# Rounding and rests of the linear layer's weights: other engines, another order of the first products

## What was changed

VectorE rounds the first weight half in place of ScalarE, and ScalarE still rounds the second. GpSimd computes both rests, after the first pair of inverse deviations, in place of VectorE. In `first_linear` the four products of rounded rows and rounded weights come first, then the four of the rows' rests, then the two with the first weight rest, then the transposition of tile 2, then the two with the second weight rest, which now close the banks. For tiles 2 to 7 the order stays.

```diff
--- before.py
+++ after.py
@@ -138,7 +138,8 @@
         warm_ready = sem("warm_ready")
         half_ready = sem("half_ready")
         ones_ready = sem("ones_ready")
-        wl_hi_ready = sem("wl_hi_ready")
+        wl_hi_dve = sem("wl_hi_dve")
+        wl_hi_act = sem("wl_hi_act")
         wl_lo_ready = sem("wl_lo_ready")
         wa_sums = sem("wa_sums")
         wa_spread = sem("wa_spread")
@@ -246,7 +247,15 @@
                     pool.sem_inc(pool_passed)
                 pool.tensor_tensor(mi_b[:, t, :], mi_b[:, t, :], b_bc, ALU.add).then_inc(mi_b_ready, 1)
 
-            for n in range(PAIRS):
+            def weight_rest(k):
+                pool.wait_ge(wl_hi_dve if k == 0 else wl_hi_act, 1)
+                pool.tensor_tensor(wl_lo[:, k, :], wl_raw[:, k, :], wl_hi[:, k, :].bitcast(F32),
+                                   ALU.subtract).then_inc(wl_lo_ready, 1)
+
+            norm1_scale(0)
+            for k in range(K):
+                weight_rest(k)
+            for n in range(1, PAIRS):
                 norm1_scale(n)
             for t in range(T):
                 add_bias(t)
@@ -316,9 +325,8 @@
 
             def weight_round(k):
                 act.wait_ge(w_loaded[k], 16)
-                act.copy(wl_hi[:, k, :], wl_raw[:, k, :]).then_inc(wl_hi_ready, 1)
-
-            weight_round(0)
+                act.copy(wl_hi[:, k, :], wl_raw[:, k, :]).then_inc(wl_hi_act, 1)
+
             hi1(0)
             hi1(1)
             weight_round(1)
@@ -477,19 +485,17 @@
                 dve.scalar_tensor_tensor(mj_lo[:, t, :], lin_bank[t % LIN_BANKS][:, D:2 * D], rstd[:, 0, t:t + 1],
                                          mj_hi[:, t, 0:D].bitcast(F32), ALU.mult, ALU.subtract).then_inc(lin_read, 1)
 
-            def weight_rest(k):
-                dve.wait_ge(wl_hi_ready, k + 1)
-                dve.tensor_tensor(wl_lo[:, k, :], wl_raw[:, k, :], wl_hi[:, k, :].bitcast(F32),
-                                  ALU.subtract).then_inc(wl_lo_ready, 1)
+            def weight_round(k):
+                dve.wait_ge(w_loaded[k], 16)
+                dve.tensor_copy(wl_hi[:, k, :], wl_raw[:, k, :]).then_inc(wl_hi_dve, 1)
 
             dve.wait_ge(x_loaded[0], 16)
             stats1((0, 1))
             center1(0)
             center1(1)
-            weight_rest(0)
+            weight_round(0)
             lo1(0)
             lo1(1)
-            weight_rest(1)
             dve.wait_ge(x_loaded[1], 16)
             stats1((2,))
             center1(2)
@@ -694,16 +700,15 @@
 
                 nc.tensor.matmul(lin_bank[t % LIN_BANKS], hT_hi[:, f, P * t:P * t + P], wl_hi[:, f, :], start=f == 0, stop=False)
 
-            def linear_weight_rest(t, f):
-
-                nc.tensor.matmul(lin_bank[t % LIN_BANKS], hT_hi[:, f, P * t:P * t + P], wl_lo[:, f, :], start=False, stop=False)
-
-            def linear_rows_rest(t):
-
-                rows = slice(P * t, P * t + P)
-                pe.wait_ge(h_lo_ready, t + 1)
-                products(lin_bank[t % LIN_BANKS], [(hT_lo[:, f, rows], wl_hi[:, f, :]) for f in range(K)],
-                         first=False).then_inc(lin_done, 1)
+            def linear_weight_rest(t, f, last=False):
+
+                return nc.tensor.matmul(lin_bank[t % LIN_BANKS], hT_hi[:, f, P * t:P * t + P], wl_lo[:, f, :], start=False,
+                                        stop=last)
+
+            def linear_rows_rest(t, f, last=False):
+
+                return nc.tensor.matmul(lin_bank[t % LIN_BANKS], hT_lo[:, f, P * t:P * t + P], wl_hi[:, f, :], start=False,
+                                        stop=last)
 
             def linear(t):
 
@@ -717,27 +722,32 @@
 
                 for f in range(K):
                     linear_weight_rest(t, f)
-                linear_rows_rest(t)
+                pe.wait_ge(h_lo_ready, t + 1)
+                for f in range(K):
+                    ins = linear_rows_rest(t, f, last=f == K - 1)
+                ins.then_inc(lin_done, 1)
 
             def first_linear():
 
                 for t in range(2):
                     pe.wait_ge(h_hi_ready, t + 1)
                     if t == 0:
-                        pe.wait_ge(wl_hi_ready, 1)
+                        pe.wait_ge(wl_hi_dve, 1)
                     linear_rounded(t, 0)
+                pe.wait_ge(wl_hi_act, 1)
+                for t in range(2):
+                    linear_rounded(t, 1)
+                for t in range(2):
+                    pe.wait_ge(h_lo_ready, t + 1)
+                    for f in range(K):
+                        linear_rows_rest(t, f)
                 pe.wait_ge(wl_lo_ready, 1)
-                linear_weight_rest(0, 0)
-                linear_weight_rest(1, 0)
-                pe.wait_ge(wl_hi_ready, K)
-                linear_rounded(0, 1)
-                linear_rounded(1, 1)
+                for t in range(2):
+                    linear_weight_rest(t, 0)
+                transpose1(2)
                 pe.wait_ge(wl_lo_ready, K)
-                linear_weight_rest(0, 1)
-                linear_rows_rest(0)
-                transpose1(2)
-                linear_weight_rest(1, 1)
-                linear_rows_rest(1)
+                for t in range(2):
+                    linear_weight_rest(t, 1, last=True).then_inc(lin_done, 1)
 
             def neighbours(t, between=None):
```

## What the kernel has to compute

```python
h = jnp.maximum(_layernorm(x, axis=-1), 0.0)
x = x + _L0_gnn_ref(h, adj, W, b)
h = jnp.maximum(_layernorm(x, axis=-1), 0.0)
x = x + _L1_gnn_ref(h, adj, W1, a)

def _L0_gnn_ref(x, adj, W, b):
    Wi, Wj = (W[:, :Din], W[:, Din:])
    mi = jnp.einsum('bkd,od->bko', x, Wi)
    mj = jnp.einsum('bkd,od->bko', x, Wj)
    a = adj.astype(x.dtype)
    deg = a.sum(axis=1)
    return deg[None, :, None] * (mi + b) + jnp.einsum('ij,bjo->bio', a, mj)
...
```

## Where the time went without the edit

| what | us |
|---|---|
| time, median of 2 runs | 73.35 (73.34 to 73.37) |
| the profiled execution's own time | 72.97 |
| its span, slowest core | 71.1 |
| spans of the 8 cores | 70.3 to 71.1 |
| PE busy in the span | 64.9 (91%) |

### Its profile

The page is one execution under the profiler, slowest core; times in us unless marked ns, Lnnn a source line. Parts: engine busy times, 40 slices in busy tenths (PEclk is TensorE's granted clock), DMA queues, the critical chain, the costliest instruction groups (busy, mean ns, idle before and its releaser), DMA issues.

```text
span 71.1 us, 1411 instructions; the slowest of 8 cores (70.3 to 71.1 us)
## 1 busy us (share of the span) xinstructions
PE 64.9 (91%) x464; PEld 55.8 (79%) x464; DVE 51.0 (72%) x138; ACT 47.8 (67%) x85; POOL 32.6 (46%) x56
## 2 busy tenths in 40 slices
PE   3996959999999999999999998889999999999950
PEld 1324727877789999999999984369899999999940
DVE  1039689996534899738998578987999999985310
ACT  3425208599769946999964887797997998663000
POOL 1006105469857089999899540490552242140000
PEclk9999999999999999999999999999999999999999
DMA  0897999999999999999840000000000210301241
GB/s 7 249 264 134 255 354 268 313 311 366 281 371 258 309 334 325 327 343 323 339 159 0 0 0 0 5 0 0 0 0 9 106 42 0 148 0 56 91 122 39
DMA packets 4184, 11.57 MB, mean 163 GB/s; under 512 B 464, under 2 KB 976, under 8 KB 4176
## 3 DMA queue, kind: packets, MB, share of 16 engines
q1 hardware_dynamic: 4032, 11.41, 51.6%
q10 hardware_dynamic: 144, 0.07, 0.4%
HBM read 10.42 MB, written 1.05 MB: 161 GB/s over the span
## 4 chain that ended last, share of the span: by engine, by line
PE 69%; DMA 10%; DVE 8%; issue 5%; SPq 2%; ACT 2%; POOL 1%; DVEq 0%; POOLq 0%
PE single L873 18%; PE single L759 11%; PE single L760 11%; PE pair L671 10%; DMA xs<-in_front 10%; PE pair L666 5%; PE pair L695 3%; PE pair L699 3%; DVE adj_t_raw L590 2%; PE single L666 2%; DVE adj_t_raw L616 2%; PE single L699 2%; PE single L695 1%; DVE stats L427 1%; PE pair L690 1%
## 5 line engine op out<-in xcount | busy, mean ns | idle before, releaser
L759 PE MATMUL single<-mj_hi,adjT 128*128 128x258 f32 (+1 forms) x64 | 16.3, 293 | 0.0
L873 PE MATMUL single<-hh,adj_t_raw 128*128 128x128 f32 x128 | 15.7, 276 | 0.3 <-DVE adj_t_raw L616 0.3
L760 PE MATMUL single<-mj_lo,adjT 128*128 128x256 f32 x64 | 15.6, 281 | 0.0
L873 PEld LDWEIGHTS single<-hh,adj_t_raw 128*128 128x128 f32 x128 | 14.9, 192 | 0.6 <-DVE adj_t_raw L616 0.6
L759 PEld LDWEIGHTS single<-mj_hi,adjT 128*128 128x128 f32 x64 | 12.1, 189 | 0.2
L760 PEld LDWEIGHTS single<-mj_lo,adjT 128*128 128x128 f32 x64 | 12.1, 189 | 0.0
L404 ACT ACTIVATE adj_t_raw<-adj_t_raw,neg_max 128x1024 f32<-128x1024 f32 x8 | 9.2, 1146 | 2.4 <-DVE neg_max L590 2.4
L364 ACT ACTIVATE adj_t_raw<-n_bc,hh 128x512 f32<-128x512 f32 (+1 forms) x11 | 9.4, 875 | 1.6 <-PE n_bc L795 1.6
L427 DVE BATCH_NORM_STATS2 stats<-xs 128x6 f32<-128x256 f32 x16 | 6.5, 422 | 4.6 <-DMA xs<-in_front 4.3
L590 DVE CUSTOM_DVE_ANT_0 adj_t_raw<-adj_t_raw,mask_raw 128x1024 f32<-128x1024 f32 (+1 forms) x8 | 9.4, 1178 | 0.1
L273 POOL TENSOR_SCALAR xn<-xs,moments 128x256 f32<-128x256 f32 x6 | 8.2, 1369 | 2.5 <-DVE moments L431 2.5
(11 more groups left out here) (76 smaller groups left out, 106.4 us busy)
## 6 DMA issues: line engine op xcount, KB each, us to landing
adj_t_raw<-in_adj_t SPq DMA_DIRECT2D x8, 512.0 KB, 13.7
mask_raw<-in_adj SPq DMA_DIRECT2D x8, 512.0 KB, 18.8
out<-xs SPq DMA_DIRECT2D x3, 256.0 KB, 2.3
xs<-in_front SPq DMA_DIRECT2D x2, 256.0 KB, 5.4
wl_raw<-in_front SPq DMA_DIRECT2D x2, 256.0 KB, 4.3
xs<-in_front SPq DMA_DIRECT2D x1, 512.0 KB, 7.8
small<-in_front SPq DMA_DIRECT2D x1, 384.0 KB, 8.4
out<-xs SPq DMA_DIRECT2D x1, 128.0 KB, 2.0
```

Source lines behind the costliest of these rows:

```text
L759: nc.tensor.matmul(bank[:, 0:width], w, mj_hi[:, j, 0:width], start=j == 0, stop=False)
L760: ins = nc.tensor.matmul(bank[:, 0:D], w, mj_lo[:, j, :], start=False, stop=j == T - 1)
L873: ins = nc.tensor.matmul(o_bank[t % O_BANKS][:, 0:H], pT[t % 2][:, j, :], hh[:, j, 0:H], start=j == 0, stop=j == T - 1)
```

## Expected

Tile 2's load of x, landing at 9.10 us, then TensorE nearly without a gap, was taken as the bound; 0.24 - 0.02 = 0.22 us leaves the chain and nearly all reaches the end: 73.15 us, range 72.9 to 73.6.

## Timing with the edit

New time over old: 1.0262, so slower.

| kernel | us, median | ratio to before, 95% interval |
|---|---|---|
| before, 10 runs | 72.85 (72.69 to 73.37) | |
| changed, 11 runs | 74.84 (74.59 to 75.52) | 1.0262 (1.0229 to 1.0296) |

The change makes the kernel slower by 2.6%, about 2.0 us, and the time lies outside the range of 72.9 to 73.6 that the prediction gave. The profiled execution's span on its slowest core, core 1, is 73.0 us; all eight cores are longer (71.4 to 73.0, before 70.3 to 71.1).

A forecast was written before the change was run, and what follows sets the result against it.

The forecast's parts named there:

- What bounds the kernel around the change: Linear stage: x's second load lands at 9.10 us, TensorE transposes tile 2 at 10.21, then works nearly without a gap.
- Two products behind the transposition instead of three, and 0.22 us off the chain: Behind tile 2's transposition: three products, 0.70 us, become two, 0.48 us; 0.24 - 0.02 = 0.22 us leaves the chain.
- GpSimd's subtractions take at most 1.48 us each and come in time: GpSimd, free at 7.30 us, delivers the rests at 8.78 and 10.26; the second is needed at 10.65, margin 0.39 us.
- The way to a slower kernel that the prediction named: GpSimd's two subtractions take 5.5 us, ending at 12.8; TensorE waits, last held-back product ends at 13.3, about 75.2 us.
- Nearly all of the gain reaches the end: TensorE stays the bound through the linear stage and neighbours' sums, so nearly all of 0.22 us reaches the end.
- The chance of 0.04 for slower: Whole kernel: chance 0.04 for slower by over 2%, beside 0.95 for within 2% and 0.01 for faster by over 2%.

## Review

### Why the prediction was wrong

**The main cause** of the 2.0 us is where VectorE's instruction fetch falls. The change takes two subtractions off VectorE and gives it one rounding, which leaves it one instruction fewer (191 to 190 in the trace). Its block of 8 KB is fetched about a fixed place in its stream, which was in a wait of 1.24 us and is now at the last result. One idle memset more on VectorE brought the changed kernel back to 1.0013 (0.9987 to 1.0039) of before. One VectorE instruction less made the kernel before, with nothing of the change, slower at 1.0229 (1.0186 to 1.0271). One more on ScalarE left the changed kernel at 1.0274 (1.0233 to 1.0315).

The cost has two terms, both read from the traces. From the start of the last product to the end of the span, on each of the eight cores:

| kernel | us, lowest to highest of 8 cores |
|---|---|
| before | 2.77 to 2.80 |
| changed | 3.46 to 4.83 |
| changed, one VectorE memset more | 2.77 to 2.83 |
| before, one VectorE instruction less | 3.41 to 4.82 |
| changed, one ScalarE instruction more | 4.16 to 5.12 |

The first term is fixed: on all eight cores VectorE starts its last result 0.37 us later (0.46 us between its wait and the result instead of 0.09). The second varies: one of the last store's 16 landings comes 0.3 to 1.7 us late, while the fetch packet, 0.6 to 1.9 us long here, is on its way. The time of the kernel goes by the slowest of eight cores, so the worst such draw counts. On core 1, the slowest of the changed kernel, 0.37 + 1.68 = 2.05 us, less the 0.19 us by which its last product started earlier than on core 3, the slowest of before, is the 1.9 us between the spans.

That the late landing waits behind the fetch packet is seen in the packets of the three kernels that have the fetch at the end (the changed one, the one before with one VectorE instruction less, and the changed one with one ScalarE instruction more). On their 24 cores the last landing came 0.84 to 0.99 us after the end of the fetch packet, whether that packet took 0.6 or 2.4 us. On 20 of the 24 the last eight 512-byte packets of the store, a sixteenth of its 64 KB, started only when the fetch packet ended, the first of them within 4 ns of that end. The records do not name the DMA engine, so that both are on the same one is a reading of these times. What makes the fetch packet short on one core and long on another no run shows.

The Trainium skill's page "Runtime: NRT & Kernel Launch", section "Instruction fetch mechanics", says that each engine's sequencer fetches the next block through a DMA queue of its own while the current one runs, and calls the cost of a crossing mostly hidden, with blocks of 16 KiB. The fetch by DMA the trace bears out. The size differs, 8 KB for VectorE's packet in queue 14 (16 KB packets stand in queue 8), and at this place the crossing was not hidden.

The prediction, step by step:

- **What bounds the kernel around the change: tile 2's load, then TensorE without a gap, and everything before tile 2's transposition at 10.21 us has slack against that load.** Right for the slowest core of before and two more. On the other five tile 2's x had landed 0.3 to 1.5 us before its statistics began; they began directly behind VectorE's subtraction for the second weight half, so there the load was not what held tile 2. After, the chain on the slowest core came from the second weight half, landed at 7.35 us and rounded until 8.00: from there eight products followed without a gap, and the transposition began at 10.18 though its rows were ready at 9.81.
- **Two products behind the transposition instead of three, and 0.22 us off the chain.** The products took 0.47 instead of 0.70 us, as forecast, but the gain failed. Tile 2's own first two products then took 0.73 us in the chain instead of 0.51, because TensorE was free at the very moment when their rows were ready, and the load of the stationary operand (0.30 us, which the prediction left out) no longer lay under a running product. On a core whose centring was undisturbed (core 3 of the changed kernel) the transposition of tile 2 began 1.64 us ahead of that of tile 3 in the chain, against 1.65 on the slowest core of before. The term was worth 0.01 us, not 0.22.
- **GpSimd's subtractions take at most 1.48 us each and come in time.** Right: 1.28 to 1.30 us each, the second done by 10.1 us at the latest, and TensorE never waited for it. The way to a slower kernel that the prediction named, subtractions at 1.37 us per 128x256 and 75.2 us in all, did not happen; that the measured 74.84 us lie near it is chance.
- **Missed: what GpSimd does to VectorE.** The prediction priced GpSimd's work alone. VectorE's centring of tile 2, 0.35 us alone, took 0.62 to 1.48 us on five of eight cores and ended just behind GpSimd's second subtraction; with that subtraction on VectorE it took 0.35 us on all eight. From the start of tile 2's statistics to its transposition it was 1.08 to 1.09 us on all eight cores of before and 1.09 to 2.21 us on those of the changed kernel, so the changed kernel left the linear stage no earlier: the neighbours' sums began at 20.5 us in the median of the cores, before at 20.3. The Trainium skill's page "GPSIMD Engine Reference", section "1. Specifications", says that GpSimd's SBUF interfaces are shared with VectorE, with contention for VectorE instructions in a 2-port mode or with two SBUF inputs; the traces agree for VectorE's subtraction, which has two such inputs (1.19 instead of 0.69 us beside GpSimd's), and for the statistics, which have one and were not held; the centring's mode no run here shows.
- **Nearly all of the gain reaches the end.** This is the step that failed and that set the sign: there was no gain to carry, and 2 us came on at the end. The time behind the last product was taken as fixed. It had been 2.77 to 2.80 us on every core, and became 3.46 to 4.83. Nothing in the prediction asked what fixed it, though the change altered the number of instructions on three engines. The chance of 0.04 for slower was too low for that.

What stays open: whether the changed kernel without the late fetch is a little faster than before. With the idle VectorE memset two measurements gave 1.0013 and 0.9979, both with intervals that hold 1.

### What to carry to other kernels

An edit that changes how many instructions an engine runs also moves its instruction fetches; look for the packets of kind "instruction" in the DMA view and see what stands under them, above all in the last few microseconds, where one late landing or one late instruction is paid in full. Before a small loss is put down to the edit, add one idle instruction on the engine that lost one: here this was worth 2.0 us, ten times the gain that was argued over. Two profiles can have different slowest cores: here the slowest ones alone made TensorE look 0.2 us earlier, and the medians of the eight made it 0.2 us later. And work moved to GpSimd is to be priced by what VectorE runs beside it, not only by its own length.

### What the runs showed of the hardware

- VectorE's fetch of 8 KB started 0.6 to 1.2 us after the start of its 188th traced instruction, with 190 or with 191 of them in all, and an ordinary instruction at that place began 0.37 us late. Another 8 KB packet of queue 14 moves with GpSimd's instructions: with two more of them it came at 42.4 instead of 45.5 us on core 1, and with one more (the kernel before with the warm-up memset on GpSimd) at 42.3. It starts 0.6 to 0.7 us after the start of GpSimd's 64th or 65th traced instruction there, so I take it for GpSimd's fetch.
- The same 8 KB took 0.3 to 0.9 us in mid-kernel and 0.6 to 2.4 us beneath the last store.
- A store of 64 KB lands in 16 parts within 0.25 us of each other; one late part holds the whole store. The late one came 0.84 to 0.99 us after the end of the fetch packet on all 24 cores that had the fetch beneath the store.
- VectorE's centring and its subtraction of two operands waited for GpSimd's running subtraction (up to 1.48 instead of 0.35 us, and 1.19 instead of 0.69), while its statistics beside the same GpSimd instruction kept their 0.42 us.
